# Self attention of a Perceiver layer: value copies, probability sums, rotation and layer-norm statistics moved

## The edit

- The values are placed into the block-diagonal operand by ScalarE, one tile ahead, not by VectorE two tiles ahead.
- The value operand gets two more columns per key head, filled once with ones. The mixing matmuls (34 columns instead of 32) then deliver the sums of the probabilities too, and VectorE's own reduction is gone. The product goes to the PSUM tile of the transposed probabilities.
- Keys are transposed, copied and placed three tiles ahead instead of two; TensorE, ScalarE and VectorE run their pieces in another order.
- The rotation sits in the projection block, after every two tiles (RT = 2, before: a block of its own, RT = 4).
- The layer-norm statistics `bn_stats` of a tile are taken right after its residual, in the loops that add it; the block between the stages keeps `bn_aggr` and the root.

```diff
+        stats_ln = sb("stats_ln", [P, QT, 6], F32)
...
-        def layer_norm(which):
+        def query_layer_norm(which):
...
-        layer_norm("query")
+        query_layer_norm("query")
...
+        def layer_norm(which, stats):
+            with ExitStack() as ln:
+                s_st = sem(f"statistics_{which}", ln)
+                s_sd = sem(f"deviation_{which}", ln)
+                with nc.Block() as block:
+                    @block.vector
+                    def _(dve):
+                        for t in range(QT):
+                            last = nc.vector.bn_aggr(mean_var[:, t, :], stats[:, t, :])
+                        last.then_inc(s_st, 1)
+                        dve.wait_ge(s_sd, 1)
+                        nc.vector.reciprocal(rstd[:], std[:])
+                    @block.scalar
+                    def _(act):
+                        act.wait_ge(s_st, 1)
+                        nc.scalar.activation(std[:], mean_var[:, :, 1], ACT.Sqrt, bias=eps[:]).then_inc(s_sd, 1)
...
                         nc.vector.tensor_tensor(row, row, pY[i], ALU.add).then_inc(s_r, 1)
+                        dve.wait_ge(s_r, after(t))
+                        nc.vector.bn_stats(stats_ln[:, bass.ds(t, 1), :].rearrange("p a n -> p (a n)"), row)
...
         RMS_EPS = 1e-6
-        layer_norm("first")
+        layer_norm("first", stats_ln)
...
         s_ep = sem("self_rms_eps_filled", s1)
+        RT = 2
+        rot = [sb(f"rot{i}", [P, RT, QK], F32, s1) for i in range(2)]
+        s_ro = sem("rotated_half", s1)
+        s_rc = sem("rotated_cosine", s1)
+        s_rf = sem("rotated", s1)
...
                 dve.sem_inc(s_cp, 2 * START)
-                with dve.Fori(0, QT // 2) as k:
-                    for i in range(2):
-                        t = k * 2 + i
-                        dve.wait_ge(s_pr, t + 1)
-                        dve.wait_ge(s_sq, 2 * t + 3)
-                        nc.vector.tensor_copy(qkv[:, bass.ds(t, 1), :].rearrange("p a n -> p (a n)"),
-                                              pC[i][:, 0:QK + KD]).then_inc(s_cp, 1)
-                        nc.vector.tensor_copy(v_sw[:, bass.ds(t, 1), :].rearrange("p a n -> p (a n)"),
-                                              pS[i][:]).then_inc(s_cp, 1)
+                cos, sin = rope[:, 0, :], rope[:, 1, :]
+                HH = HD // 2
+                def copies(t, i):
+                    dve.wait_ge(s_pr, t + 1)
+                    dve.wait_ge(s_sq, 2 * t + 3)
+                    nc.vector.tensor_copy(qkv[:, bass.ds(t, 1), :].rearrange("p a n -> p (a n)"),
+                                          pC[i][:, 0:QK + KD]).then_inc(s_cp, 1)
+                    nc.vector.tensor_copy(v_sw[:, bass.ds(t, 1), :].rearrange("p a n -> p (a n)"),
+                                          pS[i][:]).then_inc(s_cp, 1)
+                def rotate(m, i):
+                    qk = qkv[:, bass.ds(m * RT, RT), 0:QK].rearrange("p t (h d) -> p t h d", d=HD)
+                    r = rot[i][:].rearrange("p t (h d) -> p t h d", d=HD)
+                    dve.wait_ge(s_cp, 2 * after(m * RT + RT - 1))
+                    for half in range(2):
+                        to, frm = slice(half * HH, (half + 1) * HH), slice((1 - half) * HH, (2 - half) * HH)
+                        nc.vector.tensor_tensor(r[:, :, :, to], qk[:, :, :, frm],
+                                                sin[:, to].unsqueeze(1).unsqueeze(1).to_broadcast(
+                                                    [P, RT, QK // HD, HH]), ALU.mult).then_inc(s_ro, 1)
+                    dve.wait_ge(s_ro, 2 * m + 2)
+                    nc.vector.tensor_tensor(qk, qk, cos.unsqueeze(1).unsqueeze(1).to_broadcast([P, RT, QK // HD, HD]),
+                                            ALU.mult).then_inc(s_rc, 1)
+                    dve.wait_ge(s_rc, m + 1)
+                    nc.vector.tensor_tensor(qk, qk, r, ALU.add).then_inc(s_rf, 1)
+                dve.wait_ge(s_sw, 5 * 16)
+                with dve.Fori(0, QT // (2 * RT)) as k:
+                    for m in range(2):
+                        for i in range(RT):
+                            copies(k * 2 * RT + m * RT + i, i)
+                        rotate(k * 2 + m, m)
...
                 dve.wait_ge(s_rm, 2)
+                dve.wait_ge(s_rf, QT // RT)
...
-        RT = 4
-        s2 = ExitStack()
-        rot = [sb(f"rot{i}", [P, RT, QK], F32, s2) for i in range(2)]
-        s_ro = sem("rotated_half", s2)
-        s_rc = sem("rotated_cosine", s2)
-        with nc.Block() as block:
-            cos, sin = rope[:, 0, :], rope[:, 1, :]
-            HH = HD // 2
...
-                    nc.vector.tensor_tensor(qk, qk, r, ALU.add)
-        s2.close()
...
         k_bd = [sb(f"k_bd{i}", [P, DC, NB, HC, B], F32, s3) for i in range(2)]
-        v_bd = [sb(f"v_bd{i}", [P, NB, KH, 2, HD], F32, s3) for i in range(2)]
+        VW = 2 * HD + 2
+        v_bd = [sb(f"v_bd{i}", [P, NB, KH, VW], F32, s3) for i in range(2)]
...
         prob = [sb(f"prob{i}", [P, H, B], F32, s3) for i in range(2)]
-        p_sum = sb("p_sum", [P, H], F32, s3)
-        p_rec = sb("p_rec", [P, H], F32, s3)
+        p_rec = sb("p_rec", [P, H // 2, 2], F32, s3)
...
         p_last = ps("p_last", [P, 2, D], F32, s3)
-        pE, pF, pG = p_last[:, 0, :], p_last[:, 1, :].rearrange("p (c n) -> p c n", n=P), p_last[:, 0, :]
+        pF, pG = p_last[:, 1, :].rearrange("p (c n) -> p c n", n=P), p_last[:, 0, :]
+        pE = pP.rearrange("p h n -> p (h n)")[:, 0:H // 2 * VW].rearrange("p (h n) -> p h n", n=VW)
...
                     for i in range(2):
-                        step(k * 2 + i, i, 3)
+                        step(k * 2 + i, i, 4)
...
                     nc.gpsimd.memset(v_bd[i][:], 0.0).then_inc(s_vz, 1)
+                pool.wait_ge(s_vz, 2)
+                for i in range(2):
+                    for half in range(2):
+                        nc.gpsimd.memset(v_bd[i][half * B:(half + 1) * B, :, :, 2 * HD + half:2 * HD + half + 1],
+                                         1.0).then_inc(s_vz, 1)
...
                 def step(t, i, left):
-                    if left >= 2:
-                        place_keys(t + 2, i)
-                place_keys(0, 0)
-                place_keys(1, 1)
+                    if left >= 3:
+                        place_keys(t + 3, 1 - i)
+                for t in range(3):
+                    place_keys(t, t % 2)
...
                     pe.wait_ge(s_vb, 2 * NB * after(t))
-                    pe.wait_ge(s_x2, after(t - 1))
...
                         for h in range(H // 2):
-                            mm = nc.tensor.matmul(pE[b * B:(b + 1) * B, 2 * h * HD:(2 * h + 2) * HD],
-                                                  pT_s[:, h, b * B:(b + 1) * B],
-                                                  v_bd[i][:, b, 2 * h // GH].rearrange("p a d -> p (a d)"),
-                                                  start=True, stop=True)
+                            mm = nc.tensor.matmul(pE[b * B:(b + 1) * B, h, :], pT_s[:, h, b * B:(b + 1) * B],
+                                                  v_bd[i][:, b, 2 * h // GH], start=True, stop=True)
...
                     pe.wait_ge(s_ect, after(t))
+                    pe.wait_ge(s_x2, after(t - 1))
...
                 def step(t, i, left):
-                    turn_probabilities(t, i)
...
                     mix(t, i)
-                    if left >= 2:
-                        keys(t + 2, i)
+                    if left >= 3:
+                        keys(t + 3, 1 - i)
                     turn_mixed(t)
+                    if left >= 1:
+                        turn_probabilities(t + 1, 1 - i)
...
                 logits(0, 0)
+                keys(2, 0)
+                turn_probabilities(0, 0)
...
             def _(act):
-                for s in (s_kr, s_qkc, s_p, s_pc, s_ect):
-                    act.sem_inc(s, START)
+                for s, n in ((s_kr, 1), (s_qkc, 1), (s_p, 1), (s_pc, 1), (s_ect, 1), (s_vb, 2 * NB)):
+                    act.sem_inc(s, n * START)
+                act.wait_ge(s_vz, 6)
...
+                def place_values(t, i):
+                    own = qkv[:, bass.ds(t, 1), QK:QK + KD].rearrange("p a (k d) -> p (a k) d", d=HD)
+                    other = v_sw[:, bass.ds(t, 1), :].rearrange("p a (k d) -> p (a k) d", d=HD)
+                    act.wait_ge(s_en, after(t - 2))
+                    for b in range(NB):
+                        for half in range(2):
+                            rows = slice(half * B, (half + 1) * B)
+                            src = own if b == half else other
+                            nc.scalar.copy(v_bd[i][rows, b, :, half * HD:(half + 1) * HD], src[rows]).then_inc(s_vb, 1)
...
                     act.wait_ge(s_pt, after(t - 2))
-                    act.wait_ge(s_lc, 2 * after(t - 2))
...
                     nc.scalar.copy(pT_s[:], pP[:]).then_inc(s_pc, 1)
+                    if left >= 4:
```

(51 more changed lines are left out.)

## The program it belongs to

```python
x = x + cross_attention(layernorm(x), ctx)   # 16 heads, int8 fake quantization
x = x + self_attention(layernorm(x))         # below
x = x + mixture_of_experts(layernorm(x))     # 8 experts, top 2, one shared

# self_attention: 64 sequences of 64 tokens, 16 query heads, 4 key/value heads, head size 16
q, k, v = rmsnorm(x @ Wq), rmsnorm(x @ Wk), x @ Wv
q = q * cos + rotate_half(q) * sin
k = k * cos + rotate_half(k) * sin
logits = einsum('btkgh,bskh->bkgts', q / 4, k)
probs = softmax(logits)
enc = einsum('bkgts,bskh->btkgh', probs, v)
return enc.reshape(b, t, 256) @ Wout
```

## Where the time went without the edit

| what | us |
|---|---|
| median of 3 runs (lowest to highest) | 6528.0 (6514.9 to 6553.1) |
| the profiled execution's own time | 6548.4 |
| its span in the profile | 6546.9 |
| last work of the cross attention's projection to the end of the first layer norm's statistics | 5387.0 to 5400.9 |
| projections to queries, keys and values (first transpose to last copy) | 5406.1 to 5476.2 |
| rotation | 5480.0 to 5516.3 |
| self-attention loop, with its start | 5516.6 to 5827.9 |
| statistics of the second layer norm | 5828.2 to 5841.7 |

### One profiled run, no edit

One profiled execution on the slowest core, in us unless ns is written; L12 is line 12 of the kernel. 1 busy time (PEld: TensorE's weight loads), 2 busy tenths in 40 slices (PEclk: granted clock), 3 DMA queues, 4 the chain that ended last, 5 costly groups with the idle time before them and its releaser, 6 DMA issues. The chain is left out here.

```text
span 6546.9 us, 142949 instructions
## 1 busy us (share of the span) xinstructions
PE 4634.3 (71%) x49686; PEld 2154.8 (33%) x49686; DVE 5643.9 (86%) x7682; ACT 4741.1 (72%) x6485; POOL 4506.7 (69%) x3196
## 2 busy tenths in 40 slices
PE   6736666667766666666676666666666646769999
PEld 3412222222222222222222222222222233454555
DVE  7579999999999999999999999999999955872222
ACT  3329999999898898888898899999899843331111
POOL 1238888888888898888888888888898833420000
PEclk9769999999999999999999999999999978979999
DMA  3138777777777777777777777777777730010000
GB/s 119 51 73 143 139 144 143 142 140 143 141 143 137 138 147 137 136 143 140 138 138 143 140 140 142 146 139 143 139 140 143 141 99 4 0 35 3 6 6 10
DMA packets 2231970, 735.70 MB, mean 112 GB/s; under 512 B 2175779, under 2 KB 2209412, under 8 KB 2225573
## 3 DMA queue, kind: packets, MB, share of 16 engines
q1 hardware_dynamic: 2196261, 576.08, 43.4%
q0 software_dynamic: 35456, 157.33, 13.9%
HBM read 168.97 MB, written 27.26 MB: 30 GB/s over the span
## 5 line engine op out<-in xcount | busy, mean ns | idle before, releaser
L804 DVE TENSOR_SCALAR_CACHE_REDUCE scores<-ring,step 128x2048 f32<-128x2048 f32 (+2 forms) x2560 | 4782.2, 1920 | 70.4 <-PE ring L731 58.0
L863 ACT ACTIVATE n_op<-scores,bias 128x2048 uint8<-128x2048 f32 x2048 | 4076.2, 1997 | 285.5 <-DVE m_rest L811 285.4
L679 POOL CAST nT<-pairs 128x2048 f16<-128x2048 uint8 x2048 | 3791.4, 1890 | 532.5 <-DMA pairs<-n_op 513.3
L731 PE MATMUL ring<-x_all,q_op 128*128 128x512 bf16 x8192 | 2225.4, 385 | 676.5 <-DVE scores L804 585.7
L731 PEld LDWEIGHTS ring<-x_all,q_op 128*128 128x128 bf16 x8192 | 682.7, 98 | 1881.7 <-DVE scores L804 1180.0
L728 PE MATMUL ring<-x_all,q_op 128*128 128x512 bf16 x2048 | 633.0, 391 | 725.3 <-DVE scores L804 709.0
L743 PE MATMUL pO<-nT,v_op 128*32 128x128 f16 x32768 | 662.0, 224 | 157.0 <-ACT att_g L881 111.2
L743 PEld LDWEIGHTS pO<-nT,v_op 128*32 128x32 f16 x32768 | 484.3, 98 | 607.5 <-issue 512.1
L728 PEld LDWEIGHTS ring<-x_all,q_op 128*128 128x128 bf16 x2048 | 116.8, 97 | 997.8 <-DVE scores L804 979.3
L863 ACT ACTIVATION_READ_ACCUMULATOR n_op<-scores,bias 128x1 f32 x2048 | 396.0, 193 | 0.0
L1642 DVE TENSOR_TENSOR h_up<-h_gate,pUp 128x512 f32<-128x512 f32 x112 | 77.0, 687 | 298.1 <-ACT h_gate L1631 298.1
(11 more groups left out here) (195 smaller groups left out, 3553.0 us busy)
## 6 DMA issues: line engine op xcount, KB each, us to landing
x_all<-keys_transposed POOLq DMA_DIRECT2D x128, 768.0 KB, 8.6
v_st<-value_integers POOLq DMA_DIRECT2D x128, 256.0 KB, 3.5
pairs<-n_op SPq DMA_TRANSPOSE x2048, 2.8
keys_transposed<-kT_s POOLq DMA_DIRECT2D x32, 384.0 KB, 3.5
x_all<-in_x SPq DMA_DIRECT2D x2, 4096.0 KB, 14.9
cT<-in_ctx_T SPq DMA_DIRECT2D x32, 256.0 KB, 3.0
q_op<-queries_transposed POOLq DMA_DIRECT2D x384, 16.0 KB, 8.4
value_integers<-v_int SPq DMA_DIRECT2D x1, 4096.0 KB, 12.2
```

What stands on the lines that cost most here:

```text
L679: nc.gpsimd.tensor_copy(nT[par][:, j * EK:(j + 1) * EK, :].rearrange("p (a c) b -> p a c b", c=2), src).then_inc(s_un, 1)
L731: mm = nc.tensor.matmul(slot(t, j)[:, n * BANK:(n + 1) * BANK], q_op[b][:, t * P:(t + 1) * P], k_op[b][:, at + n * BANK:at + (n + 1) * BAN ...
L804: nc.vector.tensor_scalar(score[t % 2][:, at:at + width * BANK], slot(t, j)[:, 0:width * BANK], step[b][:, t:t + 1], None, ALU.mult, ALU.m ...
L863: nc.scalar.activation(n_op[par][:, j * EW:(j + 1) * EW], score[par][:, j * EW:(j + 1) * EW], ACT.Exp, bias=bias[par][:], scale=-1.0, accu ...
```

## Expected

The prediction took VectorE to bound the self-attention loop, then one chain of 8.25 us a tile. Loop 27, rotation 28 and statistics 20, less 1 for memsets, gave 74 us saved: 6454 us, range 6430 to 6486.

## Measured

Change in run time: -0.92%.

The changed kernel takes 6463.9 us (median of 6 runs, 6451.1 to 6483.0); the kernel before takes 6523.5 us by 6 runs (6502.5 to 6553.1). The ratio is 0.9908, with a 95% interval of 0.9880 to 0.9936. That is 60 us less, and anything from 42 to 78 us lies inside the interval.

A forecast was written before the change was run, and what follows sets the result against it.

The forecast's parts named there:

- the rotation's cost: Projection stage: rotation moved inside costs 7 us, plus 1 for the last block, of 36 us; 28 us gained.
- VectorE is full: Self-attention loop: VectorE's work fills the 9.16 us tile; relieved to about 3.9 us, the loop gives back 27 us.
- The value copies wait for GpSimd: Self-attention loop: VectorE's value copies take 0.9 us instead of about 0.2, seemingly waiting for GpSimd's 1.04 us key products.
- The new period of 8.25 us: Self-attention loop: one chain from logits to output projection, waits included, sets 8.25 us a tile; 27 us gained over 30 tiles.
- The statistics: Both later layer norms: statistics, 10.5 us each, go into VectorE's idle time; 20 us gained.
- The start of the loop: Before the self-attention loop: ScalarE's start waits for GpSimd's memsets; 1 us lost.
- The way to the other side: Self-attention loop: ScalarE's value copies also take 0.9 us, period 11.5 us, 70 us lost, ending at 6563 us; slower 0.02.

## Looking back

### Why the prediction was right in its sum, and where its steps missed

The prediction said 6454 us, 74 us less than 6528, in a range of 6430 to 6486. Measured were 6463.9 us, 60 us less, and 73.0 us less in the stretches that the change touches. The direction and the size hold. Two steps about the self-attention loop do not, and their errors met by chance; the rotation's cost was set too low as well. The 13 us between the medians and the traces lie inside the interval (42 to 78 us), and no run says where they are.

**The main cause.** By the two traces the time comes from three places: the self-attention loop (30.4 us), the rotation (23.8 us) and the layer-norm statistics (19.7 us); 0.9 us is lost at the loop's start. With the rotation and the statistics moved and the old loop kept, the kernel took 34 us less than before (18 to 50), so these two hold without the loop's rework. The loop's part comes from placing the keys three tiles ahead. With that edit alone, values and sums still on VectorE, the loop fell from 287.8 to 250.3 us. With the value copies moved to ScalarE alone it took 289.2 us. With everything changed except the third tile of keys it took 357.4 us.

**"VectorE is full" was wrong as the cause of the 9.16 us period.** VectorE had 8.33 us of work in 9.16 us, the third busy time of this window of the kernel before:

```profile
5751.45:5760.61 9.16, 6.80 (x62) 4.45 (x60) 8.33 (x10) 3.69 (x7) 4.04 (x4) 1.00 0.00 0
```

The missing 0.8 us was the sign. Timeline of one tile of the kernel before:

```profile
5767.79 1.94 PE L1262 MATMUL pL<-k_bd,qT 128*64 128x512 f32 x8 [1.33 <-POOL k_bd L1232]
...
5769.56 1.79 PE L1281 MATMUL p_last<-v_bd,pT_s 128*64 128x32 f32 x32
...
5771.67 0.27 PE L1253 MATMUL pK<-ident,k_rep 128*128 128x128 f32 x1
...
5772.32 0.38 ACT L1332 COPY kT<-pK 128x256 f32<-128x256 f32 x1
...
5772.86 4.04 POOL L1232 TENSOR_TENSOR k_bd<-kT,head_mask 128x512 f32<-128x512 f32 x4 [5.12 <-ACT kT L1332]
5773.02 0.92 DVE L1377 COPY v_bd<-qkv 64x64 f32 x1
...
5773.98 1.97 DVE L1377 COPY v_bd<-v_sw 64x64 f32 x2
...
5775.98 0.98 DVE L1377 COPY v_bd<-qkv 64x64 f32 x1
```

The logits (1.94), the mix, the key transposes, their copies and GpSimd's four products (4.04, to 5776.90) form a ring, and the next logits start at 5776.95, 9.16 us after the first. Their wait of 1.28 us for the keys was its mark. The prediction noted that wait and took its end for a side effect of the new order. With VectorE's work cut to 4.60 us a tile by the value copies alone, the period stayed at 9.16. VectorE was the second limit, seen once the ring was open: with the keys three tiles ahead it was busy 98% of a period of 8.03 us.

**The value copies wait for GpSimd: right.** They took 0.92 to 0.98 us each beside GpSimd's products, as in the rows above. Put back on VectorE in the changed kernel, at a time when GpSimd was idle, they took 0.19 us, and the period at full clock was 7.82 us instead of 7.74. So it was not needed to take 116.5 us of copies off VectorE; it was enough to make them at another time. The Trainium skill, page "SBUF — State Buffer", section "SBUF: two separate sides", has the shared ports of VectorE and GpSimd as an exclusive lock, for VectorE's instructions in a two-port mode or with two inputs in SBUF: one instruction holds it to its end while the other is blocked. The trace agrees: the first copy above starts 0.16 us into a product of 1.04 us and takes 0.92 us, and with the keys three tiles ahead one that starts 0.40 us into a product takes 0.69 us.

**The new period of 8.25 us was too long; the measured one is 7.70 to 7.79 at full clock.** The chain of logits, maximum, shift, exponential, transposes of the probabilities and output projection was the right one. Its last two pieces overlap on TensorE: from the start of the transposes to the next logits it took 1.89 us, not the 2.30 of the sum, and the exponential with its wait took 1.29, not 1.35.

**The clock was left out, and took a part back.** Nine of 31 intervals ran at a mean granted clock of 0.82 and were 9.33 to 9.46 us long, 15 us more in all. This makes the mean 8.30 us, next to the predicted 8.25 for another reason, and that is luck. What stood ahead of a dip is one wait of TensorE of 1.0 to 1.1 us for the product with the reciprocals, which every tile has. With the key transposes done twice in that stretch the wait was 0.7 us at most, no steady tile dipped, and the loop took 242.0 us. In the kernel before with keys three ahead, where TensorE is as busy (84%) but waits in several pieces of at most 0.5 us, none dipped either. The Trainium skill, page "TensorE: Matmul & The Clock Gate", section "A second HAM failure mode: psum-queue depth-cycling", reports of a bf16 kernel that frequent short idle times between groups of matmuls made the clock swing between its two levels. The trace agrees that short waits are enough, with 0.82 in every second tile of most of the loop's second half; but the kernel with waits of at most 0.5 us in the steady loop did not swing. What stays open is how often: the loops with a wait of up to 1.4 us for the keys dipped three times in 31 tiles, those with a wait of up to 1.1 us eight or nine times, and the one with waits of up to 2.9 us in most of its tiles.

**The rotation: right mechanism, cost sized 5 us too small.** It was to cost 7 us in the projection stage and 1 for its last block, 8 us of the 36, so 28 us gained. From the first to the last copy of a projection the stage took 73.4 us instead of 63.4, 10 us more, with TensorE waiting 7.9 us for VectorE's copies. From the last copy to the end of the key scaling it took 7.0 us instead of 4.3, so the last block cost 2.8 us. The gain was 23.8 us, from the 36.6 us that the block of its own had taken. The blocks took 2.6 to 2.8 us rather than 2.5.

**The statistics: as predicted.** 20 us were predicted, 19.7 measured, in two places. **The start of the loop: as predicted.** 1 us was to be lost while ScalarE waits for GpSimd's memsets, and 0.9 was measured.

**The way to the other side did not come.** It had the value copies at 0.9 us each on ScalarE; they take 0.24 us there. Its period of 11.5 us is not worked out in the prediction: 3.6 us of copies and ScalarE's other 3.9 us make 7.5.

### What to carry to other kernels

An engine that is busy 91% of a period need not be what sets it. Look for the ring that closes at exactly the period, through the wait that stands in front of a busy engine, and count which tile each piece serves. Deepening the prefetch of the keys by one tile opened such a ring without another buffer. Alone it made the loop 37.5 us shorter, more than the whole rework (30.4 us), though the rework has the shorter period at full clock (7.74 us against 8.03): dips of the clock took 15 us back. So after a rework look at the period tile by tile with the granted clock beside it. In this loop TensorE was better off with a little more work than with one long wait.

### What the runs showed of the hardware that was not expected

- Four extra transposes a tile on TensorE made the loop 15.4 us shorter (257.4 to 242.0): the granted clock then stayed at 1.00 in every tile but the first and the last.
- The same copy on VectorE, 64 elements in each of 64 partitions, took 0.18 to 0.21 us or up to 0.98 us, by whether GpSimd had a product under way.
- In the projection stage GpSimd's normalisation of a tile went from 1.22 to 1.47 us on average (up to 1.90) beside the rotation, and single rotation products from 0.82 to 1.07 us. It looks as if the two engines slow each other there, but no run took them apart.
